# An LSTM and a GRU over 32 segments: scaled update gate ahead of the candidate's sum, late wide groups in steps 17 to 28, last propagation judged on its tanh

## The edit

GRU's scaled update gate zc is made by DVE ahead of the sum of the candidate, where it was made after the LSTM's third sum. The 12 late wide groups go one to each of steps 17 to 28. The propagation's bias is written at the start of the step that propagates, where it was written at the end of the step before. After the last GRU step the propagated state is no longer made: its tanh is compared with the tanh kept from the warm-up's end, straight into gap_real. For that, edge_g is copied from the tanh, ahead of the propagation's state at g = 23, where it was copied from h_prop behind it.

```diff
--- before.py
+++ after.py
@@ -65,7 +65,7 @@
 FRONT = 52
 WIDE_BANKS = (4, 5, 6)
 HEAD_GROUPS = 12
-LATE_STEPS = (17, 18, 19, 21, 22, 23, 25, 26, 27, 29, 30, 31)
+LATE_STEPS = tuple(range(17, 29))
 STAGES = 4
 
 
@@ -1233,7 +1233,7 @@
                 last.then_inc(gru_bias, 1)
 
             def propagation_bias(i):
-                dve.wait_ge(wide_taken, groups_until(i))
+                dve.wait_ge(wide_taken, groups_until(i - 1))
                 fast_bias(slots(gru_bank(P_))[:, 0], (4 + P_) * N).then_inc(p_bias, 1)
 
             def total(dst, tiles, done, by=1):
@@ -1367,13 +1367,13 @@
                 hi, lo = prop_parts[:, :, 0, :], prop_parts[:, :, 1, :]
                 dve.wait_ge(p_tanh, k + 1)
                 if g == GRU_WARM - 1:
+                    v.tensor_copy(edge_g[:], g_gates[:, P_])
                     dve.wait_ge(keep_made, g + 1)
                     chain(v.tensor_scalar(h_end[:], g_gates[:, P_], state_scale[:], None, ALU.mult))
                     v.tensor_copy(h_prop[:, :, 1:SEGS], h_end[:, :, 0:SEGS - 1])
                     first_state(h_prop[:, :, 0:1]).then_inc(prop_made, 1)
                     dve.wait_ge(prop_made, k + 2)
                     both_parts(prop_parts, h_prop[:], prop_high, k + 1, prop_ready)
-                    v.tensor_copy(edge_g[:], h_prop[:])
                     return
                 v.tensor_scalar(hi, g_gates[:, P_], state_scale[:], None, ALU.mult).then_inc(prop_high, 1)
                 if gru_rough(g + 1):
@@ -1386,9 +1386,9 @@
                                            op1=ALU.subtract).then_inc(prop_ready, 1)
                     v.tensor_scalar(h_prop[:], g_gates[:, P_], state_scale[:], None, ALU.mult).then_inc(prop_made, 1)
 
-            def differ(n, diff, a, b):
+            def differ(n, diff, a, b, into=gap_max):
                 chain(v.tensor_tensor(diff, a, b, ALU.subtract))
-                return v.tensor_reduce(out=gap_max[:, n:n + 1], in_=diff, axis=AX.XY, op=ALU.max,
+                return v.tensor_reduce(out=into[:, n:n + 1], in_=diff, axis=AX.XY, op=ALU.max,
                                        apply_absolute_value=True)
 
             def real_gap(n, scale):
@@ -1428,7 +1428,11 @@
                 for _ in lstm_at(i):
                     lstm_sum(i, 0)
                     lstm_sum(i, 1)
+                for g in propagated_at(i):
+                    if p_biased(g) == g // CHUNK + 1:
+                        propagation_bias(i)
                 for g in candidate_at(i):
+                    gru_zc(g)
                     gru_sum(C_, c_mm, c_sum, g + 1, gru_rough(g))
                 for _ in lstm_at(i):
                     lstm_u(i)
@@ -1439,7 +1443,6 @@
                     for n in H_STAGES:
                         dve.wait_ge(stored[n], 16 * stage_total(n))
                 for g in candidate_at(i):
-                    gru_zc(g)
                     gru_state(g)
                 for _ in lstm_at(i):
                     lstm_sum(i, 3)
@@ -1450,7 +1453,8 @@
                 for _ in lstm_at(i):
                     lstm_o(i)
                 for g in propagated_at(i):
-                    gru_propagate(g)
+                    if g + 1 < GRU_STEPS:
+                        gru_propagate(g)
                 for _ in lstm_at(i):
                     lstm_state(i)
                 if i == LSTM_STEPS:
@@ -1459,10 +1463,8 @@
                     gru_sum(R_, r_mm, r_sum, g + 1, gru_rough(g))
                     gru_rh(g)
                     gru_sum(Z_, z_mm, z_sum, g + 1, gru_rough(g))
-                    if gru_prop(g) and p_biased(g) == g // CHUNK + 1:
-                        propagation_bias(i)
-            dve.wait_ge(prop_made, GRU_STEPS // CHUNK + 1)
-            gru_gap(h_prop[:, :, 0:SEGS - 1], edge_g[:, :, 1:SEGS], SEGS - 1)
+            dve.wait_ge(p_tanh, GRU_STEPS // CHUNK)
+            chain(differ(2, gap_h[:, :, 0:SEGS - 1], g_gates[:, P_, :, 0:SEGS - 1], edge_g[:, :, 0:SEGS - 1], gap_real))
             all_near(slice(0, 3), near_made)
             dve.wait_ge(near_mm, 1)
             v.tensor_scalar(again[0:1, :], ps[0:1, Z_, 0:1], P - 0.5, None, ALU.is_lt).then_inc(verdict, 1)
```

## What the kernel has to compute

```python
# layer 0: LSTM
a = x_t @ Wx + b + prev_h @ Wh
i, f, o = sigmoid(a[:, :H]), sigmoid(a[:, H:2*H]), sigmoid(a[:, 2*H:3*H]); g = tanh(a[:, 3*H:])
next_c = f * prev_c + i * g
next_h = o * tanh(next_c)
# layer 1: GRU on x + layer 0, CHUNK_SIZE = 4
z = sigmoid(concat(x_t, h) @ Wz + bz)
r = sigmoid(concat(x_t, h) @ Wr + br)
h_cand = tanh(concat(x_t, r * h) @ Wh + bh)
h_new = (1 - z) * h + z * h_cand
h_next = tanh(h_new @ Wp + bp) if (t + 1) % 4 == 0 and t < T - 1 else h_new
# x = x + lstm(x); x = x + gru(x)
```

## Where the time went without the edit

| | |
|---|---|
| time before, median of 3 runs | 1131.98 us (1130.61 to 1134.01) |
| profiled execution | 1122.19 us, span of its slowest core 1120.5 us |
| PE busy | 1064.8 us, 95% |
| DVE busy | 816.8 us, 73% |
| ACT busy | 544.6 us, 49% |
| POOL busy | 244.8 us, 22% |
| granted TensorE clock, mean of a core | 0.99 |

### One profiled run, no edit

How to read it: one execution, slowest core, us unless ns; L and a number is a source line. 1 busy time by engine, 2 the same in 40 slices (tenths; PEclk the granted TensorE clock), 3 DMA queues, 4 the chain that set the end, 5 groups by cost and what they waited for, 6 DMA issues and landing times.

```text
span 1120.5 us, 71105 instructions; the slowest of 8 cores (1113.9 to 1120.5 us)
## 1 busy us (share of the span) xinstructions
PE 1064.8 (95%) x32476; PEld 1058.0 (94%) x32476; DVE 816.8 (73%) x2299; ACT 544.6 (49%) x1507; POOL 244.8 (22%) x507
## 2 busy tenths in 40 slices
PE   2999999999999999999999999999999999999995
PEld 1999999999999999999999999999999999999994
DVE  6967444436667678888888888888888878888885
ACT  2576466645556444444444444444444444444441
POOL 1011011011111111122222222222222222222221
PEclk9999999999999999999999999999999999999997
DMA  8986233232111111111111111111111111111100
GB/s 274 281 252 181 73 95 95 79 87 69 41 51 51 42 41 34 33 33 37 31 39 42 33 42 42 42 33 36 39 33 42 42 42 33 41 34 33 42 15 14
DMA packets 54405, 72.82 MB, mean 65 GB/s; under 512 B 3536, under 2 KB 36304, under 8 KB 51664
## 3 DMA queue, kind: packets, MB, share of 16 engines
q1 hardware_dynamic: 54096, 68.19, 20.4%
HBM read 47.20 MB, written 20.97 MB: 61 GB/s over the span
## 4 chain that ended last, share of the span: by engine, by line
PE 87%; DVE 7%; DMA 2%; issue 2%; ACT 1%; DVEq 0%; SPq 0%; ACTq 0%
PE ps L555 68%; PE ps L577 19%; DMA kept_store<-shared 2%; DVE zc L1341 1%; DVE pre L1243 1%; DVE fresh L1348 1%; DMA xs<-in_x 1%; DVE g_parts L1360 1%; ACT shared L778 1%; DVE shared L1357 1%; DVE g_both L1243 0%; DVE piece_max L1100 0%; DVE g_parts L1358 0%; ACT g_both L789 0%; ACT gates L789 0%
## 5 line engine op out<-in xcount | busy, mean ns | idle before, releaser
L555 PE MATMUL ps<-h_parts,arena 128*128 128x64 f16 (+1 forms) x11968 | 375.6, 191 | 4.0 <-DVE h_parts L1313 3.4
L555 PEld LDWEIGHTS ps<-h_parts,arena 128*128 128x128 f16 x11968 | 358.3, 98 | 4.9 <-DVE h_parts L1313 3.7
L555 PE MATMUL ps<-x_parts,arena 128*128 128x64 f16 (+1 forms) x7872 | 245.2, 192 | 1.7 <-issue 1.6
L555 PEld LDWEIGHTS ps<-x_parts,arena 128*128 128x128 f16 x7872 | 234.9, 98 | 1.8 <-issue 1.7
L1243 DVE TENSOR_REDUCE pre<-ps 128x128 f32<-128x384 f32 x336 | 182.5, 554 | 45.0 <-PE ps L555 44.9
L577 PE MATMUL ps<-g_both,arena 128*128 128x128 f16 x3328 | 192.5, 221 | 5.7 <-issue 2.1
L577 PEld LDWEIGHTS ps<-g_both,arena 128*128 128x128 f16 x3328 | 189.3, 99 | 6.3 <-issue 6.3
L1243 DVE TENSOR_REDUCE g_both<-ps 128x128 f32<-128x384 f32 (+1 forms) x286 | 153.5, 537 | 48.9 <-PE ps L555 47.6
L789 ACT ACTIVATE gates<-pre,back_half 128x128 f32<-128x128 f32 x252 | 100.2, 398 | 177.2 <-DVE pre L1243 176.9
L789 ACT ACTIVATE g_both<-g_both,back_half 128x128 f32<-128x128 f32 x176 | 70.8, 402 | 187.1 <-DVE g_both L1243 186.0
L555 PE MATMUL ps<-g_parts,arena 128*128 128x64 f16 (+1 forms) x4592 | 148.1, 192 | 10.8 <-DVE g_parts L1360 8.5
(11 more groups left out here) (124 smaller groups left out, 1014.6 us busy)
## 6 DMA issues: line engine op xcount, KB each, us to landing
shared<-kept_store SPq DMA_DIRECT2D x104, 256.0 KB, 2.9
kept_store<-shared SPq DMA_DIRECT2D x64, 256.0 KB, 2.5
arena<-in_weights SPq DMA_DIRECT2D x15, 1024.0 KB, 16.8
xs<-in_x SPq DMA_DIRECT2D x4, 1024.0 KB, 21.5
out<-shared SPq DMA_DIRECT2D x16, 256.0 KB, 2.1
h_raw<-in_h SPq DMA_DIRECT2D x1, 2.0 KB, 1.6
bias_raw<-in_biases SPq DMA_DIRECT2D x1, 16.0 KB, 2.7
```

The source lines that it names most:

```text
L555: ins = mm(slots(b)[:, 1:1 + parts, m, :], part(piece, w)[:, n * D + m * P:n * D + (m + 1) * P], state[:, n, 0:parts, :], start=first and ...
```

## Measured

Change in run time: -0.74%.

| | before | after |
|---|---|---|
| time, median of 7 runs | 1132.39 us (1129.14 to 1134.01) | 1123.44 us (1120.07 to 1127.64) |
| ratio | | 0.9926, 95% interval 0.9904 to 0.9947 |
| profiled execution | 1122.19 us | 1120.07 us |
| spans of the 8 cores in it | 1113.9 to 1120.5 us | 1104.8 to 1117.4 us |

The ratio stands for 8.4 us (0.0074 x 1132). The two profiled executions differ by 2 us only, because the one of before was faster than all the timed ones; the traces are used for where the waits are, the timed runs for how much they are worth.

What follows compares the result with a forecast made beforehand. TensorE (PE), busy for 95% of the span, was taken to set the pace, so only its idle time could be won. 5.4 + 3.4 + 0.5 + 1.2 - 0.2 = 10.3 us gave 1121.7 us, between 1118 and 1126.

Steps and rivals of the forecast that it cites:

- The gate fits into an idle time of VectorE: In propagating steps, zc fits VectorE's 0.38 us idle ahead of the candidate's sum, shortening the chain: 18 steps, 5.4 us.
- the 2.4 us at the end: Longest wait for g_parts, at the end where no LSTM work hides it; left out of the 5.4 us gain.
- the rival: zc and bias delay the candidate's sum in each of 88 GRU steps by 0.1 us: about 1136 us; slower given 0.02.
- Filling the holes: At steps 20, 24 and 28, without a wide group, three waits for h_parts go once filled: 3.4 us.
- The waits in the early, rough propagations: Four waits, 2.1 us in all, shrink by only 0.5 us, since the bias now stands in their chain.
- The end: After the last tanh, state operations of 0.91 us and scaling by state_back, 0.21 us or more, go: 1.2 us.
- The copy at the warm-up's end: Copying edge_g at step 23 of the GRU costs 0.2 us once.
- the sum of three waits: Over the whole kernel, the gain is PE's waits in the propagation, the holes and the end: 10.3 us, 0.9%.

## Looking back

### Why the prediction came out near, and which step failed

Forecast were 1121.7 us with a range of 1118 to 1126 and a gain of 10.3 us; measured were 1123.44 us and 8.4 us (ratio 0.9926, interval 0.9904 to 0.9947). That the time fell into the range is in part luck: two things that the sum lacked or had too small, of opposite sign and several us each, nearly cancelled.

The main cause of the gain is that TensorE, busy for 95% of the span, lost waits for data that its profile lists with 11.9 us. Two parts of the change do most of it. With the scaled update gate alone put back behind the LSTM's third sum the kernel took 0.9984 of before instead of 0.9926, 6.6 us more. With the late wide groups alone put back, so that three steps have none again (the "holes"), it took 0.9964, 4.3 us more. Each of the two has some 3 us of uncertainty, so which of them is larger is not shown. They are not independent: their effects need not add up.

- **The gate fits into an idle time of VectorE and shortens the chain by what TensorE waits there: held.** The listed waits for the new state fell from 8.5 to 2.4 us on the slowest core; the 2.4 us at the end, with no LSTM work beside, stayed as said. The candidate's sum started 0.04 us later, and the rival (every GRU step 0.1 us longer, 1136 us) did not show.
- **Filling the holes removes 3.4 us: held.** Those waits are zero. The waits in the early, rough propagations fell by 1.3 us, where 0.5 was forecast. That is the gate's work: with the gate alone put back they stay at 2.1 us, and with only the gate moved in the kernel before they are 0.4 us, so writing the bias later costs some 0.4 us.
- **The end gives 1.2 us: held.** TensorE's last wait fell from 3.35 to 2.19 us. The copy at the warm-up's end cost 0.1 us, not 0.2.
- **"The change moves no matmul out of the kernel, so the gain is the sum of three waits": this step failed.** The listed waits came to 11.9 us (10.3 forecast), the time to 8.4 us. The delays of TensorE, counted from the start of one matmul to the start of the next, show why.
  - *A listed wait is worth more than its listed length.* The list counts from the end of the matmul before, 0.19 us after its start, while an undelayed one starts every 0.03 us. From the warm-up's end to the last matmul 5.0 us of listed waits went, and 8.2 us of delay with them, of which 1.2 us came back as other short delays.
  - *The clock gave some more.* Around a hole TensorE waited three times, 2.45 us in all, and then ran at 1.2 GHz for a while: the next wide group took 4.90 us instead of 3.57. The eight cores had 12 and 14 such stretches around the holes in two executions before and none after. With the gate moved but the holes kept there were 5 (before, gate moved alone) or 3 (after, late groups put back), with the holes filled but the gate behind 3: either edit removes most of them. The mean granted clock of all cores rose from 0.9918 (25 runs before on one chip) to 0.9943 (7 runs after). By that the gain is 2.8 us at most (0.0025 of 1120 us), by the count of the stretches some 1.7 us; both are estimates.
  - *Late blocks of instructions took more back.* TensorE's instructions come in blocks of 16 KB, 127 matmuls each. From the warm-up's end to the last matmul the delays at the borders of blocks were 11.4 us a core in the changed kernel, against 2.4 and 5.5 us in two executions of the kernel before: 6 to 9 us lost. That these are late blocks is shown by their place, 127 matmuls or a multiple apart, and by the packets: each of the 105 listed waits of this kind ends 1.2 to 1.7 us after a packet of instructions has landed. That other transfers make them late is shown too: with the loads of the kept x products cut from 256 KB to 8 KB in 72 steps, these delays fell from 11.4 to 6.1 us, that part of the span from 624.5 to 619.3 us, and the time to 1115.02 us (0.9865).
- **Why TensorE meets late blocks more often when its waits are gone.** In the profiled executions the three kernels with the gate behind lost 2.4, 5.5 and 7.9 us a core at the borders, the three with it ahead 11.4, 11.5 and 12.2. That fits a TensorE that asks for its blocks at a quicker pace when hardly a wait is left. It is argued from these six executions; single cores overlap (1.3 to 10.9 us against 4.2 to 19.0), and two executions of the same kernel already differ by 3.1 us. The timed runs do not decide it: the cut of the loads won 0.47% in the kernel before (interval of its ratio 0.9928 to 0.9978) and 0.61% in the changed one. No run changed the refill's own pace.
- **The slowest core counts.** In the 7 runs after, the slowest core stood 6.5 us above the mean of the eight (1120.9 against 1114.4); in the 25 runs before on one chip it was 5.1 us (1129.5 against 1124.4). So the mean core gained 10.0 us and the slowest 8.6, if the 7 runs after were on a chip like that one, which is not on record. Late blocks hit cores unequally: one core of the changed kernel had 3.1 us of issue waits and a span of 1104.8 us, another 8.6 us and 1117.4 us, with the same program and the same listed waits for data.

### What to carry to other kernels

- In a chain that the bound engine waits for, look for an operation whose inputs are ready early and for an idle time of its engine ahead of the chain; here one operation of 0.34 us, moved, was worth 6.6 us (with some 3 us of uncertainty) over 18 waits and what followed from them.
- A listed wait is not its cost. Count from the start of one instruction to the start of the next: here 5.0 us of listed waits were 8.2 us of delay, and more than half of the delay at the borders of blocks was in pieces too short to be listed.
- When the bound engine's last waits are removed, look for "issue" waits at regular counts of instructions, and at how they differ by core. Compare them with the traffic that runs beside: cutting 72 loads to a 32nd of their size gained 6.9 us, as much as the best single edit.
- Profile a kernel twice before the difference of two traces is believed: here the first trace of before was faster than all of its 7 timed runs, and lost 3.1 us less at the borders of blocks than the second.

### What the runs showed of the hardware that was not expected

- TensorE's instructions arrive in 256 packets of 16 KB, and it stands at their borders for 0.15 to 1.1 us at a time in the kernel after; with the gate moved alone one core had 27 such listed waits. In all traces together each of these waits ends 1.2 to 1.7 us after a packet has landed.
- Of the 11.4 us that a core of the kernel after lost at the borders between the warm-up's end and the last matmul, 6.2 us are in delays that the list of waits leaves out as too short.
- The clock fell after three waits of 1.15, 0.51 and 0.79 us with matmuls between them; the granted clock was 0.84 from 279 to 283 us and 0.73 from 283 to 287 us, and a group of 64 matmuls took 1.33 us longer.
- The same kernel before took 1130.84 us in the median on one chip and 1125.81 us on another, a difference of 0.4% that is more than half of what the change is worth, at the same mean granted clock (0.9918 and 0.9917).
